# Stacking the keys of a cross-attention in two steps, and moving mask, shift and sum work between engines

**Trace summary.** The page is one execution under the profiler, slowest core; times in us unless marked ns, Lnnn a source line. Parts: engine busy times, 40 slices in busy tenths (PEclk is TensorE's granted clock), DMA queues, the critical chain, the costliest instruction groups (busy, mean ns, idle before and its releaser), DMA issues. The chain is left out here.

```text
span 2390.1 us, 63861 instructions
## 1 busy us (share of the span) xinstructions
PE 1871.5 (78%) x24523; PEld 1303.0 (55%) x24523; DVE 1409.6 (59%) x3029; ACT 1166.7 (49%) x1847; POOL 1234.4 (52%) x618
## 2 busy tenths in 40 slices
PE   3677888877888887787878787888776877499996
PEld 1355555554555555455555555555543555388885
DVE  3556656655566665555665566666647777644443
ACT  2355555555565555555555555655544444033332
POOL 2356656555566655556655566654534543134442
PEclk9898989888898988889998889989887556599998
DMA  3566766666676666667666676666544332457775
GB/s 100 126 124 134 159 129 131 123 125 129 131 158 134 125 127 126 130 149 143 128 124 127 127 156 138 135 124 126 96 146 154 122 122 80 167 169 228 224 225 143
DMA packets 238956, 332.51 MB, mean 139 GB/s; under 512 B 67700, under 2 KB 206772, under 8 KB 238403
## 3 DMA queue, kind: packets, MB, share of 16 engines
q1 hardware_dynamic: 229860, 316.36, 57.0%
q0 software_dynamic: 8832, 12.06, 2.6%
HBM read 163.02 MB, written 31.98 MB: 82 GB/s over the span
## 5 line engine op out<-in xcount | busy, mean ns | idle before, releaser
L390 POOL TENSOR_TENSOR p_sum<-p_sum,pT 128x1024 f32<-128x1024 f32 x256 | 646.2, 2524 | 309.9 <-ACT pT L596 295.9
L596 ACT ACTIVATE pT<-scored,lift 128x512 f32<-128x512 f32 (+1 forms) x832 | 544.4, 684 | 240.8 <-PE scored L715 226.7
L482 DVE CUSTOM_DVE_ANT_0 junk<-key_ring,mbias 128x898 bf16<-128x898 f32 (+1 forms) x512 | 512.2, 1022 | 232.8 <-issue 228.8
L715 PE MATMUL scored<-qst,kst 128*128 128x64 f16 x6656 | 325.2, 200 | 280.8 <-ACT pT L596 225.5
L715 PEld LDWEIGHTS scored<-qst,kst 128*128 128x128 f16 x6656 | 266.6, 103 | 397.2 <-ACT pT L596 260.1
L457 DVE SCALAR_TENSOR_TENSOR kl<-key_ring,bks,kh 128x384 f16<-128x384 f32 (+1 forms) x256 | 161.8, 635 | 357.9 <-ACT kh L583 357.7
L681 PE MATMUL key_ring<-wvp,cp 128*128 128x256 f16 (+1 forms) x2496 | 306.4, 277 | 18.3 <-issue 16.1
L583 ACT ACTIVATE kh<-key_ring,bks 128x384 f16<-128x384 f32 (+1 forms) x256 | 152.2, 594 | 292.7 <-DMA kst<-kl 197.8
L681 PEld LDWEIGHTS key_ring<-wvp,cp 128*128 128x128 f16 (+1 forms) x2496 | 237.1, 100 | 71.1 <-issue 30.5
L387 POOL TENSOR_TENSOR p_sum<-pT 128x1024 f32<-128x1024 f32 x32 | 75.7, 2367 | 357.3 <-ACT pT L596 357.3
L738 PE MATMUL o_acc<-pT,v 128*32 128x128 f32 x6656 | 258.0, 291 | 0.0
(11 more groups left out here) (224 smaller groups left out, 2419.8 us busy)
## 6 DMA issues: line engine op xcount, KB each, us to landing
cx<-in_ctxT SPq DMA_DIRECT2D x32, 1601.0 KB, 10.8
w1p<-wsp SPq DMA_DIRECT2D x23, 1408.0 KB, 7.8
kst<-mbias SPq DMA_DIRECT2D x32, 898.0 KB, 8.8
kst<-kh SPq DMA_DIRECT2D x512, 52.1 KB, 2.3
msk<-in_mask SPq DMA_DIRECT2D x64, 400.2 KB, 10.1
kst<-mbias SPq DMA_DIRECT2D x32, 768.0 KB, 12.7
kst<-kh SPq DMA_DIRECT2D x512, 48.0 KB, 2.7
wsp<-w_parts SPq DMA_DIRECT2D x24, 704.0 KB, 3.8
```

The lines of the kernel that those rows point to most:

```text
L390: pool.tensor_tensor(p_sum[:], p_sum[:], pT[:, u], ALU.add).then_inc(added, 1)
L482: dve.tensor_tensor_reduce(junk[:, n % 2, :, 0:MPAIR[half]], ring[:, at:at + 2, 0:MPAIR[half]], mbias[:, j, MS[2 * half]:MS[2 * half] + 2 ...
L596: act.activation(pT[0:n, u, HALF * half:HALF * half + HALF], scored[0:n, half, :], ACT.Exp, bias=lift[0:n, 0:1], scale=SSCALE).then_inc(ex ...
L715: mm = pe.matmul(scored[0:n, half, S * (h % PAIRS):S * (h % PAIRS) + S], kst[:, place, rows], qst[:, j, h, :], start=True, stop=True, skip ...
```

**Timings so far.**

- time, median of 3 (lowest to highest): 2400.99 us (2395.29 to 2407.18)
- the profiled execution: time, span: 2391.89 us, 2390.1 us
- TensorE matmul busy: 1871.5 us, 78% of the span
- VectorE / GpSimd / ScalarE busy: 1409.6 / 1234.4 / 1166.7 us
- hardware queue of the transfers, share of 16 DMA engines: 57.0%
- stacking transfers: 1536 (512 `kl`, 1024 `kh`), 48 to 52.1 KB each, landing 2.3 to 2.7 us after issue

**Computes.**

```python
def xattn(q, k, v, attention_mask, Wq, bq, Wk, bk, Wv, bv):
    # q (32, 64, 256); k = v = ctx (32, 1601, 256); mask (32, 64, 1601)
    qp = (q @ Wq.T + bq).reshape(b, 64, 16, 16).transpose(0, 2, 1, 3)
    kp = (k @ Wk.T + bk).reshape(b, 1601, 16, 16).transpose(0, 2, 1, 3)
    vp = (v @ Wv.T + bv).reshape(b, 1601, 16, 16).transpose(0, 2, 1, 3)
    scores = einsum("bhqd,bhkd->bhqk", qp, kp) / sqrt(256)
    scores = where(attention_mask == 1, -inf, scores)
    return einsum("bhqk,bhkd->bhqd", softmax(scores), vp)
x = x + xattn(layernorm(x), ctx, ctx, mask, ...)
x = x + self_attention(layernorm(x))
x = x + mixture_of_experts(layernorm(x))
```

**Change tried.** The high keys are stacked once from `kh` (8 transfers for a half); the low keys follow (8), and then one transfer copies rows 1 to 16 of `kst` to rows 17 to 32, after a wait for the first eight: 17 for a half in place of 24. The last mask chunk (MA3) is copied by VectorE in place of SyncE, the mask's last chunk is made by GpSimd (MQ) in place of VectorE, the shift row (SPR) is written by VectorE in place of ScalarE, with the limits taken there and not ahead of it. Tile 0 of the weights joins GpSimd's running sum, and TensorE no longer sums it. The orders and the bank table are drawn up anew.

```diff
+STACKED = 16 * (PAIRS + 1)
-SUMMED = range(1, 11)
+SUMMED = range(0, 11)
-PE_ORDER = steps("S0 K0 S1 K1 S2 K2 O S3 S4 M0 K3 S5 K4 M1 S6 S7 W0 W1 S8 M2 M3 S9 K5 M4 S10 W2 W3 S11 M5 S12 K6 S13 S14 W4 W5 S15 M6 M7  "
-                 "S16 K7 W6 S17 S18 M8 M9 V0 S19 S20 M10 W7 W8 W9 M11 S21 S22 V1 S23 S24 W10 M12 M13 S25 V2 W11 M14 M15 W12 V3 V4 T V5  "
+PE_ORDER = steps("S0 K0 S1 K1 O S2 S3 K2 S4 M0 W0 S5 K3 S6 M1 S7 K4 W1 S8 M2 S9 K5 M3 S10 S11 W2 M4 M5 S12 S13 K6 S14 W3 W4 M6 M7 K7 S15  "
+                 "S16 M8 M9 W5 W6 V0 S17 S18 M10 M11 V1 S19 W7 S20 M12 M13 W8 W9 S21 V2 S22 M14 M15 W10 S23 V3 S24 V4 S25 T V5 W11 W12  "
                  "V6")
...
-POOL_ORDER = steps("QB A2 A3 A4 A5 A6 A7 A8 A9 A10 CL0 CL1 CL2 CL3")
-DVE_ORDER = steps("N KL0 KL1 R X0 KL2 X1 KL3 KL4 X2 X3 X4 KL5 X5 KL6 X6 X7 KL7 X8 X9 X10 X11 MA2 X12 X13 X14 X15 SH MP MA1")
-SP_ORDER = steps("MD3 QR CX QS MD0 ST0 ST1")
+POOL_ORDER = steps("QB A1 A2 A3 A4 A5 A6 A7 A8 CL0 A9 CL1 A10 CL2 CL3 MQ")
+DVE_ORDER = steps("N MA3 R KL0 X0 KL1 X1 KL2 KL3 KL4 X2 X3 KL5 X4 X5 KL6 X6 X7 KL7 X8 X9 X10 X11 X12 X13 MP X14 X15 SH MA2 SPR MA1")
+SP_ORDER = steps("CX QR QS MD0 ST0 ST1")
...
-                        for r in range(PAIRS):
-                            for z, src in enumerate((kh, kh, kl)):
-                                sp.dma_start(kst[1 + DH * z:1 + DH * z + DH].rearrange("p (t r) k -> p t r k", t=DC)[:, :, r, cols],
-                                             src[DH * r:DH * r + DH, :, cols]).then_inc(stacked[part], 16)
+                        for at, src, landed in ((1, kh, high_stacked), (1 + 2 * DH, kl, stacked)):
+                            for r in range(PAIRS):
+                                sp.dma_start(kst[at:at + DH].rearrange("p (t r) k -> p t r k", t=DC)[:, :, r, cols],
+                                             src[DH * r:DH * r + DH, :, cols]).then_inc(landed[part], 16)
+                        sp.wait_ge(high_stacked[part], (b + 1) * (16 * PAIRS))
+                        sp.dma_start(kst[1 + DH:1 + 2 * DH, :, cols], kst[1:1 + DH, :, cols]).then_inc(stacked[part], 16)
...
+                    def mask_tail(b, j):
+
+                        pool.wait_ge(mask_in, 32 * b + 32)
+                        after(pool, laid[KC - 1], b - 1)
+                        pool.tensor_tensor(hold_p[:], lift[0:1], lift[0:1], ALU.add)
+                        pool.tensor_scalar(mbias[:, j, MS[3]:NM], msk[:, KS[3]:NK], 1, -MASKED, ALU.is_equal, ALU.mult).then_inc(tail_ready, 1)
...
+                    def spread_shift(b, j):
+
+                        dve.wait_ge(mt_done, b + 1)
+                        dve.tensor_scalar(qst[0:1, j].rearrange("o h q -> o (h q)"), ring[0:1, BANK["T", 0]:BANK["T", 0] + 2].rearrange("o s k -> o (s k)"),
+                                          MOST_SHIFT, -MOST_SHIFT, ALU.min, ALU.max).then_inc(qaug_ready, 1)
...
-                        after(act, stacked[k // (KPROJ // 2)], b * (16 * 24))
+                        after(act, stacked[k // (KPROJ // 2)], b * STACKED)
```

More of the change, by code:

```diff
@@ L87, in steps @@
     return [(w.rstrip("0123456789"), int("0" + w.lstrip("ABCDEFGHIJKLMNOPQRSTUVWXYZ"))) for w in text.split()]
-PE_ORDER = steps("S0 K0 S1 K1 S2 K2 O S3 S4 M0 K3 S5 K4 M1 S6 S7 W0 W1 S8 M2 M3 S9 K5 M4 S10 W2 W3 S11 M5 S12 K6 S13 S14 W4 W5 S15 M6 M7  "
-                 "S16 K7 W6 S17 S18 M8 M9 V0 S19 S20 M10 W7 W8 W9 M11 S21 S22 V1 S23 S24 W10 M12 M13 S25 V2 W11 M14 M15 W12 V3 V4 T V5  "
+PE_ORDER = steps("S0 K0 S1 K1 O S2 S3 K2 S4 M0 W0 S5 K3 S6 M1 S7 K4 W1 S8 M2 S9 K5 M3 S10 S11 W2 M4 M5 S12 S13 K6 S14 W3 W4 M6 M7 K7 S15  "
+                 "S16 M8 M9 W5 W6 V0 S17 S18 M10 M11 V1 S19 W7 S20 M12 M13 W8 W9 S21 V2 S22 M14 M15 W10 S23 V3 S24 V4 S25 T V5 W11 W12  "
                  "V6")
-ACT_ORDER = steps("E0 KH0 E1 KH1 E2 E3 E4 KH2 E5 KH3 E6 KH4 E7 E8 E9 E10 KH5 E11 E12 KH6 E13 E14 E15 E16 KH7 CH0 E17 E18 E19 E20 VH0 CH1  "
-                  "E21 E22 VH1 E23 E24 E25 VH2 CH2 CH3 VH3 VH4 SPR VH5 VH6")
-POOL_ORDER = steps("QB A2 A3 A4 A5 A6 A7 A8 A9 A10 CL0 CL1 CL2 CL3")
-DVE_ORDER = steps("N KL0 KL1 R X0 KL2 X1 KL3 KL4 X2 X3 X4 KL5 X5 KL6 X6 X7 KL7 X8 X9 X10 X11 MA2 X12 X13 X14 X15 SH MP MA1")
-SP_ORDER = steps("MD3 QR CX QS MD0 ST0 ST1")
-BANK = {("K", 0): 4, ("K", 1): 0, ("K", 2): 2, ("K", 3): 3, ("K", 4): 4, ("K", 5): 4, ("K", 6): 0, ("K", 7): 4,
+ACT_ORDER = steps("E0 KH0 E1 KH1 E2 E3 E4 E5 KH2 E6 E7 KH3 KH4 E8 E9 KH5 E10 E11 E12 E13 KH6 E14 KH7 CH0 E15 E16 VH0 E17 E18 E19 VH1 E20  "
+                  "CH1 E21 VH2 E22 E23 CH2 VH3 E24 E25 VH4 VH5 CH3 VH6")
+POOL_ORDER = steps("QB A1 A2 A3 A4 A5 A6 A7 A8 CL0 A9 CL1 A10 CL2 CL3 MQ")
+DVE_ORDER = steps("N MA3 R KL0 X0 KL1 X1 KL2 KL3 KL4 X2 X3 KL5 X4 X5 KL6 X6 X7 KL7 X8 X9 X10 X11 X12 X13 MP X14 X15 SH MA2 SPR MA1")
+SP_ORDER = steps("CX QR QS MD0 ST0 ST1")
+BANK = {("K", 0): 3, ("K", 1): 2, ("K", 2): 4, ("K", 3): 3, ("K", 4): 2, ("K", 5): 4, ("K", 6): 4, ("K", 7): 4,
         ("M", 0): 0, ("M", 1): 0, ("M", 2): 0, ("M", 3): 2, ("M", 4): 0, ("M", 5): 2, ("M", 6): 0, ("M", 7): 2,
[2 rows of a table removed]
[2 rows of a table added]
 def holders():
@@ L216, in program @@
             lift = sb1("lift", [P, 1])
+            hold_p = sb1("hold_p", [1, 1])
             hold_v = sb1("hold_v", [P, 2])
@@ L219, in program @@
             mx = sb1("mx", [P, PAIRS, 2])
-            top_m = sb1("top_m", [P, PAIRS])
             m8 = sb1("m8", [P, PAIRS], BF16)
@@ L229, in program @@
             wp_high, wp_ready = sem("weights_high_parts"), sem("weight_parts_ready")
-            mask_in, mask_ready = sem("mask_in"), sem("mask_ready")
+            mask_in, mask_ready, tail_ready = sem("mask_in"), sem("mask_ready"), sem("mask_tail_ready")
             laid = [sem(f"mask_laid{c}") for c in range(KC)]
@@ L235, in program @@
             q_stored = sem("queries_stored")
-            stacked = [sem(f"keys_stacked{j}") for j in range(2)]
+            high_stacked, stacked = ([sem(f"{n}{j}") for j in range(2)] for n in ("high_keys_stacked", "keys_stacked"))
             rot_ready, qr_in = sem("turned_weights_ready"), [sem(f"queries_turned{j}") for j in range(2)]
@@ L240, in program @@
             m_done, m_read = sem("max_scores_done"), sem("max_scores_read")
-            m_all, m8_done = sem("maxima_joined"), sem("m8_done")
+            m8_done = sem("m8_done")
             mt_done, qaug_ready = sem("maxima_turned"), sem("qaug_ready")
@@ L301, in load @@
                         sp.dma_start(cx[:], a["ctxT"][bass.ds(b, 1)].rearrange("o (c p) k -> p (o c) k", p=P)).then_inc(ctx_in, 16)
-                        after(sp, mask_ready, 2 * b)
+                        after(sp, mask_ready, b)
+                        after(sp, tail_ready, b)
                         for half in range(2):
@@ L328, in stack_keys @@
                         cols = HALVES[part]
-                        for r in range(PAIRS):
-                            for z, src in enumerate((kh, kh, kl)):
-                                sp.dma_start(kst[1 + DH * z:1 + DH * z + DH].rearrange("p (t r) k -> p t r k", t=DC)[:, :, r, cols],
-                                             src[DH * r:DH * r + DH, :, cols]).then_inc(stacked[part], 16)
+                        for at, src, landed in ((1, kh, high_stacked), (1 + 2 * DH, kl, stacked)):
[4 more added lines that the diff above has]
+                        sp.dma_start(kst[1 + DH:1 + 2 * DH, :, cols], kst[1:1 + DH, :, cols]).then_inc(stacked[part], 16)
                     def lay_mask(b, j, c):
-                        after(sp, st_done, HT * b + (2 * GT * (c + 1) - HT if c < KC - 1 else 0))
-                        if c == 0 and not has_later(b - 1):
-                            sp.wait_ge(mask_ready, 2 * b + 2)
+                        after(sp, st_done, HT * b + (2 * GT * (c + 1) - HT))
+                        if not has_later(b - 1):
+                            sp.wait_ge(mask_ready, b + 1)
                         sp.dma_start(kst[MASK_AT:P, :, chunk(c)],
@@ L351, in period @@
                                 stack_keys(b + 1, n)
-                            elif kind == "MD" and n == KC - 1 and do_a:
-                                lay_mask(b, j, n)
-                            elif kind == "MD" and n < KC - 1 and do_b:
+                            elif kind == "MD" and do_b:
                                 lay_mask(b + 1, 1 - j, n)
@@ L397, in period @@
                                 low_context(b + 2, j, n)
+                            elif kind == "MQ" and has_later(b):
+                                mask_tail(b + 2, j)
                             elif kind == "QB" and has_later(b):
@@ L409, in _ @@
                     pool.wait_ge(q_kept, DC * NCH)
+                    mask_tail(0, 0)
                     prepare_queries(0, 0, 0)
@@ L478, in maxima @@
                         p, at = 4 * t + r, BANK["M", n]
+                        if n % PAIRS == 0:
+                            dve.wait_ge((mask_ready, tail_ready)[n // PAIRS], b + 1)
```

(28 more changed lines are left out.)

**Outcome.** New time over old: 0.9242, so faster.

Over the same runs the kernel before took 2398.14 us and the changed kernel 2218.52 us (medians of four each): ratio 0.9242, 95% interval 0.9193 to 0.9291. About 180 us are gone.

A forecast was written before the change was run, and what follows sets the result against it. It took SyncE's queue to bound the 32-batch loop: 8.7 us of stacking issues and 0.67 us of mask copy, together 9.4 us, 7 counted; 32 x 7 = 224 us from 2401, about 2175 us, range 2085 to 2300.

The forecast's parts named there:

- SyncE's queue sets the pace of the loop before: Attention over the context, 32 batches: SyncE's queue issues without a real pause, 53.8 us from one mask copy to the next.
- The mask copy costs the queue its issue, 0.67 us: Head of SyncE's queue in each batch: taking one mask copy off it was to save 0.67 us.
- The 14 stacking issues are worth 8.7 us a batch: Key stacking on SyncE's queue: 14 of 48 issues go, at about 0.62 us each, 8.7 us per batch.
- the fear that the large transfer lands late: Strongest way to be slower: last stacking transfer lands 8 us after issue, 1.5 us more a batch, 2450 us; slower's chance 0.06.
- The wait for the first eight transfers is hidden by the next eight: Before each half's last transfer: eight other issues, about 5 us, should hide the queue's wait for the first eight to land.
- The moved work is off the path: Work moved to VectorE (mask copy about 2.1 us) and GpSimd (add about 2.5 us) leaves all engines below 44.4 us a batch.
- 7 us a batch, 224 us: Gain counted in the loop: 7 of the 9.4 us per batch, since engines won't fit perfectly; 32 x 7 = 224 us.
- one batch of 53.8 us: The period of SyncE's queue, from one mask copy at its head to the next, from which the forecast worked.
- 44.4: The us per batch at which SyncE's queue alone would come out after the change, with 9.4 us gone.

**Why the time fell in the range and its parts did not.**

The main cause of the gain is the last mask chunk's move from a transfer on SyncE's queue to a copy on VectorE. With that move alone in the kernel before, the time was 2220.26 us, ratio 0.9282 (0.9260 to 0.9304); the full change gave 2218.52 us, 0.9242 (0.9193 to 0.9291). With that chunk alone put back on the queue, the changed kernel took 2303.24 us, 85 us more.

- *SyncE's queue sets the pace of the loop before: right.* It waited only 0.4 of 51.9 us per batch for other engines, and taking a single transfer off it, the mask chunk's, brought a batch to 46.4 us: 5.5 us times 31 batches, 170 us against 173 measured. That the scores got their mask sooner is not the reason: in the whole kernel before they waited for it once, for 0.7 us.
- *The mask copy costs the queue its issue, 0.67 us: wrong, and the step that failed.* The forecast priced a transfer by its own issue. The 0.9 MB copy was worth 173 us, 5.5 us a batch. Behind it the next issues stood, that is, they took longer than the usual 0.6 us: the two of the turned queries 3.55 us and the one of the context 2.36 us, against 1.33 and 0.40 us without it. The signs were in the trace before: two stacking issues that took 5.57 us behind the second mask copy, where two take 1.24 us freely. That the issues stand because the transfers ahead haven't drained is the reading that fits all these rows; whether it is the copy's bytes or the number of its pieces was not tried.
- *The 14 stacking issues are worth 8.7 us a batch: wrong here.* With two-step stacking alone in the kernel before (34 transfers a batch in place of 48), 95 us were gained, 3.1 us a batch: the stacking got 5.9 us shorter, but the part of the queue's time ahead of it 2.8 us longer. With the mask chunk already moved the two steps gave nothing: with 48 transfers put back, the changed kernel took 2208.83 us.
- *Why they give nothing on top.* The same price was missed once more. Each half now ends with one large transfer of 384 or 416 KB, and the mask's loads stand behind it: one issue takes 1596 ns in the median, against 552 ns with 48 transfers. Per batch, on the mean, the stacking issues take 29.8 us in place of 36.3, but the mask's loads 4.2 us in place of 1.2, and the queue waits 3.8 us for scores in place of 0.5. Nor is the second half's stacking complete sooner: in one batch with two steps its issues run from 1074.96 to 1087.12 us and the last transfer lands 6 to 7 us later, some 19 us; with 48 transfers they run from 1069.44 to 1085.42 us and the last lands 2 to 3 us later, some 18.5 us. With the large transfer left out after batch 0, a mask load's issue takes 552 ns again, and the kernel 42 to 53 us less (2165.67 us). So the fear that the large transfer lands late was right in kind, but not that the kernel would be slower; whether its landing or its 0.8 MB a batch ate the two steps' gain was not separated.
- *The wait for the first eight transfers is hidden by the next eight: right.* In 500 us of the changed kernel it is not among the queue's waits.
- *The moved work is off the path: right, and its new orders bring little.* With both the stacking and the mask chunk put back, the changed orders, shift row, mask tail and sums took 2407.34 us, 0.62% more than before (0.39% to 0.85%). With the mask chunk on VectorE and 48 transfers in both, the new orders took 0.9215 (0.9187 to 0.9243) of the time before and the old ones 0.9282 (0.9260 to 0.9304): some 0.7%, once the queue is relieved.
- *7 us a batch, 224 us: mis-sized.* The batch fell by 5.6 us, the time by 180 us. The forecast also took one batch of 53.8 us for the mean of 51.9, so by its own terms the queue alone would have come out at 42.5 us, not 44.4. That the range held 2218.52 us was luck in part: two terms were wrong in opposite ways, the mask chunk far too small, the stacking far too large.

The Trainium skill, page "DMA: Bandwidth & Descriptors", section "Issuing engines are not separate DMA queues", says that transfers started by different engines all run on the same 16 DMA engines, and that starting them from several engines saves only issue time. No run here started these transfers from a second engine, so none shows either. What they show is a case of one engine: a mask copy of 0.9 MB slowed the issues of unrelated loads behind it, and doing that copy on VectorE, without a transfer, gave the 173 us.

**What to carry to other kernels.**

When one queue issues without pause, don't price its work by issue counts: look for issues longer than the usual one (here 5.57 us for two against 1.24 us) and ask which large transfer stands ahead of them. Before you take a wait in a profile for one, see when the value that is waited for was there: of the 34.8 us that the profile of the kernel before gives this queue, 29.9 are no wait, as the keys were there before the issue began. A copy within the on-chip memory that an idle engine can do in 2 us may cost a busy queue more than twice that. Two cures of one bottleneck don't add up: the mask copy's move gave 173 us alone, the two-step stacking 95 us alone, and all of it together 180 us; only trying each part in the kernel before and undoing it in the changed one showed which carried it.

**What the runs showed of the hardware that was not expected.**

The issue of a stacking transfer has a median of 594 ns but took up to 6324 ns in the kernel before, and 8531 ns after, both right behind the second mask copy of 768 KB. Loads far from the change moved with it: with everything else alike, the context's 1.6 MB landed later with two steps than with 48 transfers each time, 11.9 against 10.8 us after its issue in the old orders, 17.3 against 14.9 us in the new ones with the mask chunk on SyncE, and 14.3 against 7.3 us with the mask chunk on VectorE. With the large transfers left out after batch 0 it landed after 8.5 us. Why larger transfers at the end of a half delay it was not tried.

GpSimd's subtraction of the context's parts got slower without any change to it. Its group on the page of before, then after (busy us, mean ns):

```profile
L371 POOL TENSOR_TENSOR cp<-cx,cp 128x768 f16<-128x768 f32 (+1 forms) x128 | 221.3, 1759 | 56.3 <-ACT cp L554 56.3
```

```profile
L373 POOL TENSOR_TENSOR cp<-cx,cp 128x768 f16<-128x768 f32 (+1 forms) x128 | 318.0, 2492 | 60.4 <-ACT cp L574 60.4
```

In the new order two of its four pieces run while VectorE copies the mask: they take 6.54 us together from 1028.66 us on, beside VectorE's copies at 1027.17 and 1031.60 us, where a piece alone takes 1.67 us. The Trainium skill, page "GPSIMD Engine Reference", section "1. Specifications", says that GpSimd's ports to the on-chip memory are shared with VectorE and contended by some of its instructions; the trace fits that, though no run separated it. The slowdown came with the new order and not with VectorE's added mask copy: with 48 transfers and that copy back on SyncE's queue the mean was still 2322 ns. What it cost in time no run shows.
